# The 32 last LSTM steps moved into the main loop's block, with the input projection copied into PSUM by ScalarE, and an earlier first transpose of tile 0

## The edit

The functions of the second block are moved to the end of each engine's part of the main block, and its end no longer separates the two. The waits that GpSimd made at the end of the main block are made by the queues and engines that need them. In the last steps the product with the identity is left for step 0 alone; for the others ScalarE copies the stored projection into the banks, two parts before the step's first tanh and the third, whose bank is shared, behind the step's second tanh. For tile 0 the first quarter is transposed ahead of the merges of the second, and the two additions to `wih` stand behind those merges.

```diff
             @block.sync
...
+                def load_back(r, s):
+
+                    sp.wait_ge(x_seeded, r - (BACK - 1))
+                    sp.dma_start(xp_slot[s], xp_dram[:, bass.ds(r + OFF, 1), :].rearrange("k o g -> k (o g)")).then_inc(xp_back[s], 16)
+                    sp.wait_ge(last_out, r - (BACK - 2))
+                    sp.dma_start(x1_slot[s], x1_dram[:, bass.ds(r + OFF, 1), :].rearrange("k o d -> k (o d)")).then_inc(x1_back[s], 16)
+                    bases(r)
+
+                sp.wait_ge(freed, QC * L)
+                sp.wait_ge(base_stored, 16 * OFF)
+                for s in range(BACK):
+                    bases(s)
+                with sp.Fori(0, WARM // BACK - 1) as i:
+                    for s in range(BACK):
+                        load_back(BACK * i + BACK + s, s)
...
             @block.gpsimd
...
-                pool.wait_ge(base_stored, 16 * OFF)
-                pool.wait_ge(x1_stored, 16 * L)
-                pool.wait_ge(in_stored, 16 * L)
...
             @block.scalar
...
+                act.wait_ge(in_stored, 16 * L)
+
+                def last_step(r, s, first, final):
+                    u = s % 2
+                    ahead = (s + 1) % BACK
+
+                    def seed(j):
+
+                        lo, hi = parts[j]
+                        return nc.scalar.copy(banks[1 - u][j][:, 0:hi - lo], xp_slot[ahead][:, lo:hi])
+
+                    if not final:
+                        act.wait_ge(xp_back[ahead], loads(r + 1, ahead))
+                        seed(0)
+                        seed(2)
+                    for j, (lo, hi) in enumerate(parts):
+                        act.wait_ge(gates_mm, 3 * r + (j + 1))
+                        nc.scalar.activation(xp[:, lo:hi], banks[u][j][:, 0:hi - lo], ACT.Tanh).then_inc(gates_tanh, 1)
+                        if j == 1 and not final:
+
+                            act.wait_ge(gates_tanh, 3 * r + 2)
+                            seed(1).then_inc(x_seeded, 1)
...
             @block.vector
...
-                for c in range(2):
-                    for h in range(2):
-                        merge(0, 0, c, h)
-
-                        if c == 0:
-                            v.scalar_tensor_tensor(out=wih[:, h, :], in0=gates[:, :], scalar=1.0 / D, in1=wih[:, h, :],
-                                                   op0=ALU.mult, op1=ALU.add)
+                merge(0, 0, 0, 0)
+                merge(0, 0, 0, 1)
                 turn_blocks(0, 0, 0)
+                for h in range(2):
+                    merge(0, 0, 1, h)
+
+                    v.scalar_tensor_tensor(out=wih[:, h, :], in0=gates[:, :], scalar=1.0 / D, in1=wih[:, h, :],
+                                           op0=ALU.mult, op1=ALU.add)
...
             @block.tensor
...
-        with nc.Block() as block:
...
                 def x_part(r, s):
 
                     u = s % 2
                     pe.wait_ge(xp_back[s], loads(r, s))
-                    if not isinstance(r, int) or r >= 2:
-
-                        pe.wait_ge(gates_tanh, 3 * r - 3)
-                    for j, (bank, (lo, hi)) in enumerate(zip(banks[u], parts)):
-                        if j == 1 and not (isinstance(r, int) and r == 0):
-
-                            pe.wait_ge(gates_tanh, 3 * r - 1)
-                        last = nc.tensor.matmul(bank[:, 0:hi - lo], ident[:, :], xp_slot[s][:, lo:hi], start=True, stop=False)
+                    for bank, (lo, hi) in zip(banks[u], parts):
+                        last = nc.tensor.matmul(bank[:, 0:hi - lo], ident[:, :], xp_slot[s][:, lo:hi], start=True, stop=True)
                     last.then_inc(x_part_mm, 1)
...
-                def body(r, s, first, final):
+                def last_step(r, s, first, final):
                     u = s % 2
                     h_part(r, u, first)
-                    if not final:
-                        x_part(r + 1, (s + 1) % BACK)
                     for k in range(KD):
                         pe.wait_ge(last_h, 2 * r + (k + 1))
                         nc.tensor.transpose(turned_of[k][:, 0:P], h_slot[u][:, k * P:(k + 1) * P], ident[:, :]).then_inc(last_hT_mm, 1)
                     if not first:
-                        logits(r - 1, 1 - u)
+                        last_logits(r - 1, 1 - u)
...
```

More of the change, by code:

```diff
@@ L467, in quarter, with steps, loads @@
             return raw[:, u, :, c * W:(c + 1) * W]
+        x_part_mm, gates_mm, gates_tanh = sem("x_part_mm"), sem("gates_mm"), sem("gates_tanh")
+        x_seeded = sem("x_seeded")
+        last_cell, last_cell_tanh, last_h = sem("last_cell"), sem("last_cell_tanh"), sem("last_h")
+        last_hT_mm, last_hT, last_logit = sem("last_hT_mm"), sem("last_hT"), sem("last_logit")
+        last_pick, last_part, last_out = sem("last_pick"), sem("last_part"), sem("last_out")
+        bases_back, tables = sem("bases_back"), sem("tables")
+        parts = [(0, 2 * D), (2 * D, 3 * D), (3 * D, G4)]
+        banks = [[ps_g[0], ps_t[0], ps_o[0]], [ps_g[1], ps_t[0], ps_o[1]]]
+        turned_of = [ps_h, ps_t[1]]
+        h_slot = [flat[:, 1024:1024 + D], h2[:, :]]
+        hT_slot = [xnT, hT]
+        PER = OFF // WARM
+        assert PER * WARM == OFF and WARM % BACK == 0
+        def steps(eng, body):
+            body(0, 0, True, False)
+            with eng.Fori(0, WARM // BACK - 1) as i:
+                for s in range(BACK):
+                    body(BACK * i + 1 + s, (1 + s) % BACK, False, False)
+            for s in range(1, BACK):
+                body(WARM - BACK + s, s, False, s == BACK - 1)
+        def loads(r, s):
+            return 16 // BACK * r + (16 - 16 // BACK * s)
         with nc.Block() as block:
@@ L515, in _, with bases @@
                     sp.dma_start(x1_slot[s], x1_dram[:, OFF + s, :]).then_inc(x1_back[s], 16)
+                def bases(r):
+                    sp.dma_start(wh[:, bass.ds(r * PER, PER), 0:D], base_dram[:, bass.ds(r * PER, PER), :]).then_inc(bases_back, 16)
+                def load_back(r, s):
[9 more added lines that the diff above has]
+                with sp.Fori(0, WARM // BACK - 1) as i:
+                    for s in range(BACK):
+                        load_back(BACK * i + BACK + s, s)
+                sp.wait_ge(bases_back, 16 * WARM)
+                sp.wait_ge(x1_stored, 16 * L)
+                sp.wait_ge(in_stored, 16 * L)
             @block.gpsimd
@@ L525, in _ @@
                 pool.sem_inc(picked, 3)
+                pool.sem_inc(last_pick, 3)
                 nc.gpsimd.memset(shift[:, :], 1.0).then_inc(shift_made, 1)
@@ L618, in _ @@
                 store_base(L - 1 - WARM, OFF - 1)
-                pool.wait_ge(base_stored, 16 * OFF)
-                pool.wait_ge(x1_stored, 16 * L)
-                pool.wait_ge(in_stored, 16 * L)
+                pool.wait_ge(freed, QC * L)
+                nc.gpsimd.memset(strict, 1.0).then_inc(tables, 1)
+                nc.gpsimd.memset(ones, 1.0).then_inc(tables, 1)
+                pool.wait_ge(tables, 2)
+                nc.gpsimd.affine_select(out=strict, in_=strict, compare_op=ALU.is_gt, fill=0.0,
+                                        base=0, pattern=[[1, P]], channel_multiplier=-1).then_inc(tables, 1)
             @block.scalar
@@ L730, in _ @@
                 state_turned(L - 1)
+                act.wait_ge(in_stored, 16 * L)
[15 more added lines that the diff above has]
+                            seed(1).then_inc(x_seeded, 1)
+                    for k in range(KD):
+                        act.wait_ge(last_cell, 4 * r + (k + 3))
+                        nc.scalar.activation(w1[:, k * P:(k + 1) * P], c2[:, k * P:(k + 1) * P], ACT.Tanh,
+                                             scale=0.5).then_inc(last_cell_tanh, 1)
+                    for k in range(KD):
+                        act.wait_ge(last_hT_mm, 2 * r + (k + 1))
+                        nc.scalar.copy(hT_slot[u][:, k, :], turned_of[k][:, 0:P]).then_inc(last_hT, 1)
+                act.wait_ge(x_part_mm, 1)
+                act.sem_inc(x_seeded, 1)
+                steps(act, last_step)
             @block.vector
@@ L946, in _, with last_pick_of @@
                 pick(L - 1 - WARM, 1)
+                def last_pick_of(r, u):
+                    dve.wait_ge(last_logit, r + 1)
+                    v.tensor_scalar(LD, ps_x[:, 0:1], BL[:, 0:1], None, ALU.add).then_inc(last_pick, 1)
+                    dve.wait_ge(last_pick, 3 * r + 4)
+                    v.tensor_scalar(LG, ps_x[:, 1:2], BL[:, 1:2], LD, ALU.add, ALU.is_gt).then_inc(last_pick, 1)
+                    dve.wait_ge(last_pick, 3 * r + 5)
+                    v.scalar_tensor_tensor(out=S2[:, 1 - u, :], in0=h_slot[u], scalar=LG, in1=S2[:, u, :],
+                                           op0=ALU.mult, op1=ALU.add).then_inc(last_pick, 1)
@@ new lines, in output @@
+                def output(r, s):
+                    u = s % 2
+                    base_of = wh[:, bass.ds(r + OFF, 1), 0:D].rearrange("k o d -> k (o d)")
```

(78 more changed lines are left out.)

## The program it belongs to

```python
def reference(x, adj, ...):
    x = x + _L0_gnn_ref(_layernorm(x, axis=-1), adj, W, a)       # x is 8192 x 256, adj is 8192 x 8192
    x = x + _L0_ffn_ref((_layernorm(x, axis=-1))[None], ...)[0]
    return x

# _L0_gnn_ref(h, adj, W, a)
    Wh = h @ W
    e = jax.nn.leaky_relu(Wh @ a[:Fout, :] + (Wh @ a[Fout:, :]).T, 0.2)
    e = e * mask + NEG * (1.0 - mask)
    attention = jax.nn.softmax(e, axis=1)
    return jax.nn.elu(attention @ Wh)

# _L0_ffn_ref: the LSTM's step, over 8192 positions, then two weighted running sums
    gates = xp + h @ W_hh.T                                      # xp = x @ W_ih + biases, 1024 wide
    i, f, g, o = jnp.split(gates, 4, axis=-1)
    c = jax.nn.sigmoid(f) * c + jax.nn.sigmoid(i) * jnp.tanh(g)
    h = jax.nn.sigmoid(o) * jnp.tanh(c)
    ...
    w = argmax(h @ W_lin.T + b_lin) * h
    return 2.0 * h + prefix(w) * fw_att + suffix(w) * bw_att
```

## The kernel as it stood

| what | before |
|---|---|
| time, median of three | 2702.72 us |
| the profiled execution's time | 2701.71 us |
| its span | 2700.1 us |
| TensorE busy | 2581.2 us, 96% of the span |
| VectorE busy | 2390.1 us, 89% |
| ScalarE busy | 2097.9 us, 78% |
| idle time of TensorE before the products with `wh` (L955), all 64 tiles | 15.9 us |
| ScalarE copy of 128x1024 from PSUM (L661), mean of one | 993 ns |
| ScalarE, from its last operation of one last step to the first tanh of the next | 1.91 us |
| from the start of one last step's recurrent product to the next one's | 5.90 us (2480.27 to 2486.17) |

### Its profile

How to read it: one execution, slowest core, us unless ns; L and a number is a source line. 1 busy time by engine, 2 the same in 40 slices (tenths; PEclk the granted TensorE clock), 3 DMA queues, 4 the chain that set the end, 5 groups by cost and what they waited for, 6 DMA issues and landing times. The chain is left out here.

```text
span 2700.1 us, 40171 instructions
## 1 busy us (share of the span) xinstructions
PE 2581.2 (96%) x10904; PEld 1990.1 (74%) x10904; DVE 2390.1 (89%) x3616; ACT 2097.9 (78%) x3171; POOL 314.4 (12%) x474
## 2 busy tenths in 40 slices
PE   7599999999999999999999999999999999996993
PEld 6477777777777777777777777777777777773662
DVE  7789999999999999999999999999999999964886
ACT  4678888888888888888888888888888888852331
POOL 5300000000000000000111111111111111111000
PEclk9799999999999999999999999999999999998996
DMA  9455555656555555555665555555555656521444
GB/s 229 101 126 133 135 136 136 147 140 148 148 144 136 135 136 135 136 145 140 148 152 134 134 130 140 144 151 142 135 130 131 149 146 151 136 77 61 132 133 147
DMA packets 106915, 370.58 MB, mean 137 GB/s; under 512 B 24448, under 2 KB 57728, under 8 KB 73984
## 3 DMA queue, kind: packets, MB, share of 16 engines
q1 hardware_dynamic: 92640, 323.50, 50.0%
q0 software_dynamic: 13824, 46.15, 4.5%
q10 hardware_dynamic: 416, 0.52, 0.1%
HBM read 315.49 MB, written 54.59 MB: 137 GB/s over the span
## 5 line engine op out<-in xcount | busy, mean ns | idle before, releaser
L955 PE MATMUL ps_o<-wh,turnd 128*128 128x257 f32 x8192 | 1849.1, 381 | 15.9 <-DVE turnd L778 15.9
L955 PEld LDWEIGHTS ps_o<-wh,turnd 128*128 128x128 f32 x8192 | 1536.4, 190 | 288.6 <-issue 47.1
L639 ACT ACTIVATE ex<-raw,small 128x512 f32<-128x512 f32 x1024 | 677.4, 709 | 173.0 <-DVE small L764 173.0
L643 ACT ACTIVATE raw<-raw,small 128x512 f32<-128x512 f32 x1024 | 676.4, 708 | 0.0
L741 DVE CUSTOM_DVE_ANT_0 raw<-t_sb,raw 128x2048 f32<-128x2048 f32 x256 | 583.7, 2281 | 94.2 <-ACT raw L629 87.5
L771 DVE TENSOR_TENSOR raw<-ex,raw 128x1024 f32<-128x1024 f32 x512 | 612.6, 1211 | 30.8 <-ACT raw L643 27.6
L629 ACT ACTIVATE raw<-raw,small 128x2048 f32<-128x2048 f32 x256 | 504.3, 1995 | 166.4 <-DMA raw<-adj 162.5
L778 DVE STREAM_TRANSPOSE turnd<-raw 128x2048 f32<-128x2048 f32 x256 | 590.2, 2306 | 4.0 <-PE ps_o L955 1.4
L976 PE MATMUL ps_g<-wih,xnT 128*128 128x512 f32 x512 | 232.9, 598 | 0.6 <-ACT xnT L654 0.6
L985 PE MATMUL ps_g<-whh,hT 128*128 128x512 f32 x512 | 230.2, 592 | 1.2 <-ACT xp L661 1.2
L976 PEld LDWEIGHTS ps_g<-wih,xnT 128*128 128x128 f32 x512 | 97.9, 192 | 98.4 <-issue 93.5
(11 more groups left out here) (184 smaller groups left out, 1735.0 us busy)
## 6 DMA issues: line engine op xcount, KB each, us to landing
raw<-adj SPq DMA_DIRECT2D x1024, 256.0 KB, 8.8
xp_dram<-xp POOLq DMA_DIRECT2D x64, 512.0 KB, 2.9
raw<-xp_dram SPq DMA_DIRECT2D x32, 512.0 KB, 3.5
wh<-x SPq DMA_DIRECT2D x32, 256.0 KB, 11.9
x_in<-x SPq DMA_DIRECT2D x64, 128.0 KB, 6.9
x_dram<-x POOLq DMA_DIRECT2D x64, 128.0 KB, 2.5
out<-wh SPq DMA_DIRECT2D x8, 1024.0 KB, 7.8
base_dram<-base POOLq DMA_DIRECT2D x32, 128.0 KB, 4.5
```

Of the source, the lines that this page charges most:

```text
L639: nc.scalar.activation(ex[:, h, g % 2, :], raw[:, u, g, c * W:(c + 1) * W], ACT.Exp, bias=BOUND1[u][:, g:g + 1], scale=1.0)
L643: last = nc.scalar.activation(piece, piece, ACT.Exp, bias=BOUND2[u][:, g:g + 1], scale=SLOPE)
L955: last = nc.tensor.matmul(ps_o[u][:, 0:D + 1], turnd[:, c % 2, b * P:(b + 1) * P], wh[:, c * BQ + b, 0:D + 1], start=c == 0 and b == 0, st ...
```

## Measured

The kernel now needs 0.98% less time.

The changed kernel took 2675.99 us (median of four runs, 2674.79 to 2677.54), against 2702.45 us for the kernel before on the same chip. The ratio is 0.9902, with a 95% interval from 0.9891 to 0.9914: 26.5 us faster. The profiled execution took 2675.81 us.

The account below looks back on a forecast made before the run. The prediction took all three touched stages to lie on the path to the end: 11 us (last steps) + 10 (gap between the blocks) + 4 (tile 0) = 25 us, giving 2677 us, range 2668 to 2688 us.

Parts of the forecast that it names:

- The last steps: In the last steps: without the identity products the second transpose follows h some 0.36 us earlier; 31 steps give 11 us.
- The forecast's 1.0 us for the first two of them: In the last steps: ScalarE's first two copies, some 1.0 us, fall into its idle 1.91 us before the first tanh.
- The gap between the blocks: From the last logits to step 0's identity product: TensorE's idle 9.88 us closes without the block's end; 10 us taken.
- Tile 0: At tile 0: first transpose some 4.8 us earlier, VectorE's waits of 1.38 and 2.82 us gone; 4 us kept.
- The way to the other side: In the last steps: TensorE's low clock doubles the recurrent products, 91 us more, 2768 us; chance of slower 0.04.

## Afterwards

### Why the prediction was right, and where its sizes were off

The kernel became 26.5 us faster mainly because the 32 last steps no longer wait, in each step, for TensorE to finish adding the stored projection (11.4 us) and no longer start behind the end of a block (9.5 us net); the rest is an earlier start at tile 0 (4.7 us). The forecast was 2677 us, with 11, 10 and 4 us for the three; it measured 2676.0. That the two agree to 1 us is in part luck: 0.8 us between the two traces are TensorE's clock at the last projection of the main loop, which the change doesn't touch (eight products took 6.27 us before and 5.21 after).

**The last steps: right, 0.38 us a step for 0.36.** The forecast read that h was complete while TensorE was still busy with the identity products of the next step, that the second transpose would follow h directly, and that ScalarE's copies would fit into its idle time. Step 1 to step 31 took 165.6 us for 176.9. On another chip, where the kernel before took 2698.0 us and the change would take 2671.6 by its ratio, the kernel with the identity products alone put back on TensorE took 2683.59 us, and the period of a step went back to 5.90 us. With only the first half of them put back it took 2671.68 us there, the change's own time, at a period of 5.52: this half runs while TensorE would idle, so it is the order behind h that costs, not the work. The copies added no wait in a step: the tanh of the last part stayed 0.86 us behind that of the part ahead of it. The forecast's 1.0 us for the first two of them was right by luck: by the rate that it took, 993 ns for 1024 columns, their 768 columns would be 0.74 us, and they took 0.60 and 0.38 us.

**The gap between the blocks: right in place, 0.5 us short in size.** The forecast took 10 us for the idle time that closes. The gap closed by 10.0 us, but step 0 then took 0.5 us longer: the forecast put only its identity product at the low clock, and the recurrent product behind it also started there, 2.46 us for 1.88. In all the low clock cost step 0 about 0.9 us more than before, and its own turn of h, which no longer waits, gave 0.4 back. That is the term of the sum that was mis-sized, 10 for 9.5, and its size depends on when the clock rises: from step 0's identity product to the recurrent product of step 1 it took 9.5 us with the change, and 8.8 and 9.8 us in two kernels with the last steps in a block of their own. With the last steps put back into a block of their own the kernel took 2681.89 us on that other chip, some 10 us more than the change, and the gap of 9.87 us was back. The forecast left open why the block's end takes so long. Without the wait for the last store the gap was 8.26 us, with that store issued by another queue 7.00, so store and issue together make 2.9 us of it. In that last run 2.7 us more are the time from the last logits to the end of the work of VectorE and GpSimd behind them, and 4.3 us pass between GpSimd's last and next instruction; of what these consist stays open.

**Tile 0: right, 4.7 us for 4.** The two waits of VectorE for TensorE, 1.38 and 2.82 us, went away as forecast, and the tiles behind kept the lead (2271.8 us before and 2272.0 after). The size depends on when TensorE's clock rises in its first quarter: with the old order put back alone the stretch at tile 0 lost 3.7 us, not 4.7, since the first of the two waits was then only 0.20 us. That kernel took 2676.85 us, against about 2671.6 for the change there, and the two intervals overlap, so this part rests on the traces more than on the times.

**The way to the other side didn't come.** The forecast feared that the idle time opened in each step, about 1 us, would bring TensorE's low clock. The idle time is 1.06 us, and the granted clock of steps 1 to 31 is 1.00.

### What to carry to other kernels

In a loop where the engines take turns, look at what an engine still has in its queue when the operand that everybody waits for arrives: work for the next step that runs past that moment delays the turn, and the part that ends before it is free. Moving only the overhang to an engine that idles is enough. A block's end lets every engine wait for the slowest one's side work; where one stage's last outputs aren't needed by the next stage's first operations, one block with waits at the places of use lets them overlap.

### What the runs showed of the hardware that wasn't expected

- At the end of the main block 4.3 us passed between GpSimd's last and next instruction where that last one issued a store whose landing nothing there waited for, and 4.3 us too where it was arithmetic and SyncE issued the store, until 0.37 us later. At the end of the next block of the kernel before, where VectorE worked last, it was 0.33 us. Why the two differ is open.
- A store of 128 KB landed 2.0 us after its issue began when it ran alone; the median of the 32 stores of its kind was 4.5 us.
- The steps run in a loop of four a turn. After the change one step in four takes about 5.55 us and the others about 5.50 to 5.52 (recurrent products at 2470.92, 2476.43, 2481.98, 2487.50); before, all took 5.90. What the 0.05 us are isn't shown.
